# Attention products with v stationary in column groups, and the order of work around them

**Profile.** How to read it: one execution, slowest core, us unless ns; L and a number is a source line. 1 busy time by engine, 2 the same in 40 slices (tenths; PEclk the granted TensorE clock), 3 DMA queues, 4 the chain that set the end, 5 groups by cost and what they waited for, 6 DMA issues and landing times.

```text
span 85.8 us, 1560 instructions; the slowest of 8 cores (83.9 to 85.8 us)
## 1 busy us (share of the span) xinstructions
PE 75.3 (88%) x570; PEld 65.0 (76%) x570; DVE 56.8 (66%) x171; ACT 52.5 (61%) x135; POOL 21.6 (25%) x43
## 2 busy tenths in 40 slices
PE   2968997959987998999999999999999969999900
PEld 1313556845977998989979989999999959999800
DVE  2009984999499699992285565676566675775670
ACT  2401238249573741566797959776977758877730
POOL 6505199800000028060005050000000398200030
PEclk9999999999999999999999999999999999999995
DMA  0969993000000000000000000000000002200001
GB/s 0 160 222 273 273 243 152 8 0 4 0 0 0 0 8 0 0 0 0 0 4 0 0 0 8 0 0 0 0 0 0 8 0 92 92 0 0 0 25 37
DMA packets 1884, 3.44 MB, mean 40 GB/s; under 512 B 339, under 2 KB 1494, under 8 KB 1750
## 3 DMA queue, kind: packets, MB, share of 16 engines
q1 hardware_dynamic: 1590, 3.03, 13.1%
q10 hardware_dynamic: 288, 0.33, 1.1%
HBM read 2.84 MB, written 0.52 MB: 39 GB/s over the span
## 4 chain that ended last, share of the span: by engine, by line
PE 48%; DVE 25%; ACT 11%; DMA 6%; POOL 5%; issue 2%
PE ps L574 12%; PE ps L641 10%; DMA X<-x_in 6%; PE ps L471 4%; POOL rstd L302 3%; ACT tanh_c L399 3%; DVE stats L731 3%; PE ps L587 3%; DVE prob L786 3%; DVE rmax L784 3%; PE ps L593 3%; PE ps L588 3%; ACT prob L375 2%; PE ps L559 2%; DVE xn L755 2%; PE ps L551 2%
## 5 line engine op out<-in xcount | busy, mean ns | idle before, releaser
L574 PE MATMUL ps<-H,W_lstm 128*128 128x128 f32 (+2 forms) x116 | 18.2, 301 | 0.8 <-DVE H L846 0.8
L574 PEld LDWEIGHTS ps<-H,W_lstm 128*128 128x128 f32 x116 | 15.9, 191 | 1.5 <-DVE H L846 1.0
L641 PE MATMUL ps<-h,W_lstm 128*128 128x128 f32 (+2 forms) x96 | 15.4, 304 | 0.0
L641 PEld LDWEIGHTS ps<-h,W_lstm 128*128 128x128 f32 x96 | 13.5, 191 | 0.3
L399 ACT ACTIVATE tanh_c<-cell 128x256 f32<-128x256 f32 (+2 forms) x22 | 7.9, 357 | 6.9 <-DVE cell L838 4.2
L302 POOL TENSOR_TENSOR rstd<-veps,minus_half 128x2 f32<-128x2 f32 x8 | 5.9, 758 | 23.2 <-DVE veps L744 23.2
L393 ACT ACTIVATE gate_i<-ps,half_bias 128x256 f32<-128x256 f32 (+2 forms) x22 | 8.9, 407 | 2.4 <-PE ps L641 1.3
L393 ACT ACTIVATE gate_o<-ps,half_bias 128x256 f32<-128x256 f32 (+2 forms) x22 | 9.3, 421 | 0.0
L393 ACT ACTIVATE gate_g<-ps,bias 128x256 f32<-128x256 f32 (+2 forms) x22 | 9.0, 409 | 0.0
L653 PE MATMUL ps<-warm_bf 128*128 128x512 bf16 x20 | 6.7, 492 | 2.2 <-DVE ones L859 1.6
L339 POOL TENSOR_SCALAR prob<-H 128x128 f32<-128x128 f32 x7 | 2.3, 324 | 25.4 <-DVE H L846 25.4
(11 more groups left out here) (97 smaller groups left out, 148.2 us busy)
## 6 DMA issues: line engine op xcount, KB each, us to landing
W_lstm<-WihT_in SPq DMA_DIRECT2D x1, 1024.0 KB, 8.0
W_lstm<-WhhT_in SPq DMA_DIRECT2D x1, 768.0 KB, 10.3
out<-prob SPq DMA_DIRECT2D x2, 192.0 KB, 1.9
X<-x_in SPq DMA_DIRECT2D x1, 256.0 KB, 6.2
wqkv<-W_qkv_in ACTq DMA_DIRECT2D x1, 192.0 KB, 6.0
X<-x_in ACTq DMA_DIRECT2D x1, 128.0 KB, 5.7
X<-x_in SPq DMA_DIRECT2D x1, 128.0 KB, 5.5
adj_both<-adj_in SPq DMA_DIRECT2D x1, 128.0 KB, 5.8
```

What stands on the lines that cost most here:

```text
L574: l = mm(as_tokens(gate_sums_of(it, gate), it), W_lstm[:, 0, it.p - 1, gate * P:(gate + 1) * P], tokens(it), start=True, stop=it.first)
L641: mm(gate_sums_of(it, gate), W_lstm[:, 1, it.p - 1, gate * P:(gate + 1) * P], before(h2, it), start=False, stop=True).then_inc(gate_sums, 1)
```

**Timings so far.**

| | before |
|---|---|
| time, median of 3 runs | 87.8 us (87.14 to 88.36) |
| the profiled execution's own time | 87.89 us |
| its span on core 5, the slowest | 85.8 us |
| spans of the 8 cores | 83.9 to 85.8 us |
| mean granted TensorE clock of the cores | 0.99 to 1.00 |
| TensorE matmul busy | 75.3 us (88%) |
| VectorE busy | 56.8 us (66%) |
| ScalarE busy | 52.5 us (61%) |
| GpSimd busy | 21.6 us (25%) |
| chain of waits, by engine | TensorE 48%, VectorE 25%, ScalarE 11%, DMA 6%, GpSimd 5% |

**Computes.**

```python
h = relu(layernorm(x))
q, k, v = split(h @ W)                                  # 4 heads of 32
attn = softmax(q @ k.T / sqrt(32) + where(adj == 0, -inf, 0))
x = x + attn @ v
h = relu(layernorm(x))
h = relu(adj @ (h @ Wg0 + bg0))
h = relu(adj @ (h @ Wg1 + bg1))
for p in 1, 2, 3, 4:                                    # windows of p tokens
    h[last token of each window] = lstm_p(window)       # p steps of an LSTM
x = x + h
```

**Modification.** The product with v now keeps v stationary (32 columns of a head, written to 32 partitions of one bank) and streams the transposed probabilities, for all heads of a group at once. Row sums are a second set of products with a stationary matrix `pick` of zeros and ones. Both results are copied to SBUF and transposed back on TensorE. On TensorE the masks and scores of group 1 stand ahead of the first transposes of probabilities, and `value(1)` stands late, into another bank. ScalarE's list is reordered with it. The second split of `hT`, the split of the graph bias and the sum of the LSTM biases go from VectorE to GpSimd. Scaling, residual and the second LayerNorm go by pairs of batch elements, where scaling went by pairs of heads. The diff lacks the declarations of semaphores and constants.

```diff
...
@@ -134,11 +131,14 @@
         hT_lo = by_group("hT_lo", [P, GT], F32R)
         qT = by_group("qT", [P, GT])
         kT = by_group("kT", [P, GT])
-        v_ext = by_group("v_ext", [P, VROW + PV])
+        v_sb = by_group("v_sb", [P, GT])
+        pick = sb("pick", [P, GB * PART])
+        oT = by_group("oT", [P, GT])
+        dT = by_group("dT", [P, P])
         prob = by_group("prob", [P, HEADS, GT])
         probT = by_group("probT", [P, HEADS, GT])
         rmax = by_group("rmax", [P, HEADS, GB])
-        rec = by_group("rec", [P, HEADS, GB])
+        rec = by_group("rec", [P, GB, HEADS])
         att = by_group("att", [P, GB, HEADS, HD])
         adj_r = by_group("adj_r", [P, GB, N])
         warm_bf = sb("warm_bf", [P, BANK], BF16)
@@ -168,6 +168,7 @@
 
         ps = ctx.enter_context(nc.psum_tensor("ps", [P, 8, BANK], F32))
         PRE_T, PRE_Q, PRE_K, PRE_V = 4, 5, 6, 7
+        V_BANK = (PRE_V, S0[0] + 3)
 
         x_loaded = [sem(f"x{g}_loaded") for g in range(GROUPS)]
         x_half_loaded = sem("x0_second_half_loaded")
...
@@ -292,8 +295,10 @@
             pool.wait_ge(pool_chain, 3)
             g_.tensor_copy(ident_bf[:], ident[:]).then_inc(consts, 1)
             g_.memset(bg_rows[:], 0.0).then_inc(bg_zeroed, 1)
-            for g in range(GROUPS):
-                g_.memset(v_ext[g][:], 1.0).then_inc(v_ones, 1)
+            g_.memset(pick[:], 0.0).then_inc(pick_zeroed, 1)
+            pool.wait_ge(pick_zeroed, 1)
+            for b in range(GB):
+                g_.memset(pick[:, b * (PART + 1):b * (PART + 1) + 1], 1.0).then_inc(pick_ready, 1)
 
             def rsqrt(layer, g, half):
 
@@ -313,12 +318,29 @@
                 for half in range(2):
                     rsqrt(0, g, half)
 
-            pool.wait_ge(lstm_w_loaded[0], 16)
-            for p in range(SPLIT):
+            def split_w(p):
                 g_.tensor_scalar(W_hi[:, p], W_lstm[:, 0, p], 1.0, 1.0, ALU.mult, ALU.mult).then_inc(w_hi_ready, 1)
                 pool.wait_ge(w_hi_ready, p + 1)
                 g_.tensor_tensor(W_lo[:, p], W_lstm[:, 0, p], W_hi[:, p].bitcast(F32), ALU.subtract)\
                     .then_inc(w_ready, 1)
+
+            pool.wait_ge(lstm_w_loaded[0], 16)
+            split_w(0)
+            pool.wait_ge(hT_ready, 2)
+            g_.tensor_tensor(hT_lo[1][:], hT[1][:], hT_hi[1][:].bitcast(F32), ALU.subtract).then_inc(hT_lo_ready, 1)
+
+            end = slice(2 * PART, ROWS)
+            pool.wait_ge(bg_loaded, 16 * ROWS // PART)
+            g_.tensor_copy(bg_parts[:], bg_rows[:]).then_inc(bg_hi, 1)
+            pool.wait_ge(bg_hi, 1)
+            g_.tensor_tensor(bg_parts[end], bg_rows[end], bg_parts[end].bitcast(F32), ALU.subtract)\
+                .then_inc(bg_ready, 1)
+            pool.wait_ge(bg_ready, 1)
+            pool.wait_ge(bias_loaded, 16)
+            g_.tensor_tensor(bias[:], lstm_b_sb[:, 0], lstm_b_sb[:, 1], ALU.add).then_inc(bias_summed, 1)
+            pool.wait_ge(bias_summed, 1)
+            g_.tensor_scalar(half_bias[:], bias[:], 0.5, 1.0, ALU.mult, ALU.mult).then_inc(bias_ready, 1)
+            split_w(1)
             for g in range(GROUPS):
                 for half in range(2):
                     rsqrt(1, g, half)
@@ -366,9 +388,7 @@
                 a_.activation(hT[g][:], ps[:, PRE_T, :], ACT.Relu).then_inc(hT_ready, 1)
 
             def read_v(g):
-                act.wait_ge(v_ones, g + 1)
-                read(v_ext[g][:, 0:VROW].rearrange("p (c e) -> p c e", e=VC)[:, :, 0:HD],
-                     ps[:, PRE_V, :].rearrange("p (c d) -> p c d", d=HD), v_done, g + 1, v_ready)
+                read(v_sb[g][:], ps[:, V_BANK[g], :], v_done, g + 1, v_ready)
 
             def exp(g, half):
                 act.wait_ge(shifted, 2 * g + half + 1)
@@ -378,6 +398,10 @@
             def read_probT(g, half):
                 b = S0[g] + half * HALF
                 read(half_of(probT[g], half), ps[:, b:b + HALF, :], probT_done, 2 * g + half + 1, probT_ready)
+
+            def read_oT(g):
+                read(oT[g][:], ps[:, S0[g], :], oT_done, g + 1, oT_ready)
+                read(dT[g][:], ps[:, S0[g] + 1, 0:N], dT_done, g + 1, dT_ready)
 
             def gates(it, some=None):
 
@@ -427,17 +451,19 @@
             read_k(0)
             read_hT(1)
             read_v(0)
-            exp(0, 0)
             read_q(1)
             read_k(1)
-            read_v(1)
+            exp(0, 0)
+            read_probT(0, 0)
             exp(0, 1)
-            read_probT(0, 0)
             read_probT(0, 1)
             exp(1, 0)
+            read_oT(0)
+            read_probT(1, 0)
             exp(1, 1)
-            read_probT(1, 0)
+            read_v(1)
             read_probT(1, 1)
+            read_oT(1)
 
             for stage in (graph_u1, graph_h1, graph_u2, graph_H):
                 for half in range(2):
@@ -498,15 +524,14 @@
 
                 pe.wait_ge(hT_ready, g + 1)
                 for b in range(GB):
-                    l = mm(ps[:, PRE_V, b * D:(b + 1) * D], hT[g][:, b * N:(b + 1) * N], wqkv[:, 2 * D:3 * D],
+                    l = mm(ps[:, V_BANK[g], b * D:(b + 1) * D], hT[g][:, b * N:(b + 1) * N], wqkv[:, 2 * D:3 * D],
                            start=True, stop=True)
                 l.then_inc(v_done, 1)
 
-            def put_mask(g, half):
-
-                for h in heads_of(half):
-                    mm(batches(ps[:, S0[g] + h, :]), ident_bf[:], mask[:].unsqueeze(1).to_broadcast([P, GB, N]),
-                       start=True, stop=False)
+            def put_mask(g, h):
+
+                mm(batches(ps[:, S0[g] + h, :]), ident_bf[:], mask[:].unsqueeze(1).to_broadcast([P, GB, N]),
+                   start=True, stop=False)
 
             def scores(g):
                 for b in range(GB):
@@ -522,15 +547,28 @@
                     l = transposed(ps[:, S0[g] + h, :], prob[g][:, h, :].rearrange("p (b n) -> p b n", b=GB))
                 l.then_inc(probT_done, 1)
 
-            def attend(g, half):
-
-                pe.wait_ge(probT_ready, 2 * g + half + 1)
-                for h in heads_of(half):
-                    for b in range(GB):
-                        c = (b * HEADS + h) * VC
-                        l = mm(ps[:, S0[g] + h, b * PV:(b + 1) * PV], probT[g][:, h, b * N:(b + 1) * N],
-                               v_ext[g][:, c:c + PV], start=True, stop=True)
-                l.then_inc(att_done, 1)
+            def attend(g):
+
+                pe.wait_ge(probT_ready, 2 * g + 2)
+                for b in range(GB):
+                    at = slice(b * N, (b + 1) * N)
+                    for h in range(HEADS):
+                        l = mm(ps[h * HD:(h + 1) * HD, S0[g], at], v_sb[g][:, b * D + h * HD:b * D + (h + 1) * HD],
+                               probT[g][:, h, at], start=True, stop=True)
+                l.then_inc(oT_done, 1)
+                pe.wait_ge(pick_ready, GB)
+                for b in range(GB):
+                    for h in range(HEADS):
+                        l = mm(ps[h * HD:(h + 1) * HD, S0[g] + 1, 0:N], pick[:, b * PART:(b + 1) * PART],
+                               probT[g][:, h, b * N:(b + 1) * N], start=b == 0, stop=b == GB - 1)
+                l.then_inc(dT_done, 1)
+
+            def attend_back(g):
+
+                pe.wait_ge(oT_ready, g + 1)
+                transposed(ps[:, S0[g] + 2, :], batches(oT[g])).then_inc(o_done, 1)
+                pe.wait_ge(dT_ready, g + 1)
+                nc.tensor.transpose(ps[:, S0[g] + 1, P:2 * P], dT[g][:], ident[:]).then_inc(d_done, 1)
 
             def mix_1(g, half):
 
@@ -664,8 +702,8 @@
             pe.wait_ge(adj_loaded, 16)
             mm(ps[0:ROWS, PRE_V, 0:N], ones[:], adjT, start=True, stop=True).then_inc(sums_done, 1)
             pe.wait_ge(mask_ready, 1)
-            put_mask(0, 0)
-            put_mask(0, 1)
+            for h in range(HEADS):
+                put_mask(0, h)
             pe.wait_ge(wqk_ready, 1)
             project(0)
             norm_T(1)
@@ -675,22 +713,25 @@
             pe.wait_ge(sums_ready, 1)
             value(0)
             project(1)
+            pe.wait_ge(hT_ready, 2)
+            put_mask(1, 0)
             pe.wait_ge(v_ready, 1)
+            put_mask(1, 3)
+            pe.wait_ge(q_ready, 2)
+            put_mask(1, 1)
+            pe.wait_ge(k_ready, 2)
+            put_mask(1, 2)
+            scores(1)
+            transpose_prob(0, 0)
+            transpose_prob(0, 1)
+            attend(0)
+            transpose_prob(1, 0)
+            attend_back(0)
             value(1)
-            transpose_prob(0, 0)
-            pe.wait_ge(q_ready, 2)
-            put_mask(1, 0)
-            pe.wait_ge(k_ready, 2)
+            transpose_prob(1, 1)
             pe.wait_ge(v_ready, 2)
-            put_mask(1, 1)
-            scores(1)
-            transpose_prob(0, 1)
-            attend(0, 0)
-            transpose_prob(1, 0)
-            attend(0, 1)
-            transpose_prob(1, 1)
-            attend(1, 0)
-            attend(1, 1)
```

(67 more changed lines are left out.)

**Predicted.** The prediction took one alternating TensorE and ScalarE chain in the attention (exp, transposes, copies, products with v) to set the pace. Reordering delays outweighed 1.4 us saved per group: 87.8 + 2.6 = 90.4 us, range 88.9 to 92.8.

**Outcome.** The kernel now needs 5.5% more time.

The changed kernel takes 92.69 us, the median of four executions, against 88.08 us before: a ratio of 1.0552, 95% interval 1.0431 to 1.0674. It is slower. The 87.8 us from which the prediction started was the median of three executions of the kernel before. Some executions, the longest of the changed kernel with 94.88 us among them, are longer than the others while some cores show a lower clock; the medians count them, and the ratios leave them out.

The account below looks back on a forecast made before the run.

Parts of the forecast that it names:

- the sum: Whole kernel: delays on the attention chain, at full-clock durations, add 2.6 us to 87.8 us, giving 90.4 us.
- exp(0,1) would wait for transposes behind the second group's scores: ScalarE, group 0: exp(0,1) stands behind the read of probT(0,0) and moves from 20.67 to 22.1 us.
- the resulting row of waits: From exp(0,1) at 22.1 us, transposes, reads, attend parts and exp(1,1) follow in a row until 32.9 us.
- both products of a group: TensorE attention: 32 products with v and 32 with pick columns take 2.3 us per group, replacing 3.71 us.
- the delay of group 1's mix: After group 1's normalization: its mix starts 2.5 us late.
- the way from exp(0,1) to the last back transposes: Attention chain of both groups, from exp(0,1) at 22.1 us to the end of group 1's back transposes at 36.0 us.
- the normalization behind them: Group 1, from 36.0 us: some 4.9 us until its first scaled adjacency.
- the column groups overlap: Products with v on TensorE: column groups overlap like the scores' row groups, 1.17 us for 32; otherwise over 5 us worse.
- a delay there passes to the end: Attention chain: from 34.30 us TensorE is on the chain nearly without a gap, so delay reaches the end.
- The strongest way to the other side: Earlier second scores keep ScalarE's softmax dense, TensorE's gaps close, 1.4 us saved per group: 86.4 us; no separate chance.
- GpSimd's new work ends before it is needed: GpSimd: the work newly given to it finishes before its results are needed; no size given.

**Why the prediction was right in direction and short in size.**

**The main cause.** ScalarE copies the first half of the transposed probabilities before it computes the exp of the second half. With the second group's scores ahead of those transposes, TensorE then idles for 2.06 us, its granted clock falls from full (2.4 GHz) to half (1.2 GHz), and the work behind the idle stretch runs at half speed: the first group's 32 products with v took 1.93 us, the second group's, at full clock, 1.08. With the two exps of each group put ahead of the copies, and nothing else changed, the kernel took 87.65 us instead of 92.69, 0.9946 (0.9907 to 0.9985) of the time of before. With only the first of the two swaps it was 1.0097 of before, with only the second 1.0537.

**The account.** The stretch from group 0's scores to group 1's first mix took 24.56 us before and 29.43 us after on core 5, the slowest of both executions. The runs below are each read on one core too, with 4.91 or 4.92 us between the two groups' scores as on core 5 after. With the idle time filled by dummy products it took 26.79 us, so the low clock is 2.64 us. With only exp(0,1) moved ahead of the first copy it took 24.86 us, 1.93 us less again, the idle stretch itself. With exp(1,1) moved as well it took 24.02 us, another 0.84 us less. That last one is 0.54 us below before, which is what remains of the change once ScalarE's order is right: 2.64 + 1.93 + 0.84 - 0.54 = 4.87 us. At full clock such cores agree within 0.02 us. The cores before ran from 24.21 to 24.96 us, so the 0.54 is good to a few tenths only, and on other cores of the changed kernel with the same distance between the scores the low clock was worth as little as 1.3 us; the slowest core sets the time.

**What failed: the sum had no term for the clock.** The prediction forecast 2.6 us more, 90.4 us, from durations all taken at full clock; 4.6 us came. It had foreseen that exp(0,1) would wait for transposes behind the second group's scores, and named the resulting row of waits, but it charged them as waiting time alone and gave the low clock nothing, where it cost 2.64 us. It put exp(0,1) at 22.1 us, and 21.52 was measured; it charged 2.3 us for both products of a group (with v and with the row-sum matrix), and the first group's took 1.93 + 1.71 us on the chain under the low clock. With the idle time filled, the stretch from group 0's scores to group 1's first mix grew by only 26.79 - 24.56 = 2.23 us, against the 2.5 us forecast for the delay of group 1's mix. That near fit is in part luck: in the run with the idle time filled, the way from exp(0,1) to the last back transposes took 13.3 us where 13.9 was forecast, and the normalization behind them 5.4 us where 4.9 was. The rule in the Trainium skill, "TensorE: Matmul & The Clock Gate", section "Part 1: The HAM clock gate", that the engine's clock is gated to 1.2 GHz or released to 2.4 GHz by how busy it has recently been, bears on this. The trace of core 5 agrees: 1.00 while it was busy, 0.50 after the idle time, and 1.00 again after some microseconds of work.

**What held: the column groups overlap.** The prediction took 1.17 us for 32 instructions from the scores, which use four row groups; the products with v in four column groups took 1.08 us at full clock. That is 34 ns per instruction. The eight for group 1's v, with as many moving columns but a stationary matrix that fills the array, took 1.06 us, 133 ns each. The Trainium skill, "TensorEngine Tiling (Array Packing)", section "Theoretical Speedup", gives up to 4x for a dimension of at most 32; no run here has the same products without column groups, so the factor itself is not measured.

**What held: a delay there passes to the end.** From group 1's first mix to the last products it was 41.93 us before and 42.01 us after.

**The strongest way to the other side came about only in part.** The prediction named as its rival that earlier scores and cheaper products could bring 86.4 us, by saving 1.4 us per group. With ScalarE's exps first, the clock high and TensorE's list as changed, 87.65 us came. Group 1's mix still waited 0.72 us for VectorE's scaled adjacency. VectorE can begin on group 1 only after the joint products, two copies and the back transposes, where before it had one half of the heads earlier. With the new attention in the old order the time was that of before (ratio 1.0000, 0.9955 to 1.0045). There group 1's products took 1.88 us instead of 3.54 on TensorE, but from their end to the mix it was 6.19 us instead of 4.93, and they started 0.32 us later: most of what the products save is given back behind them. Which of these pieces takes how much was not run apart.

**A small miss.** The prediction said that GpSimd's new work ends before it is needed. That held on core 5, not on all. On core 1 GpSimd first waited 2.27 us for the LSTM weights to land, then split them and only then the second `hT`, and TensorE idled 1.08 us for that; on core 7 it was 0.62 us. In the run with both exps first this wait was 1.30 us on the slowest core, whose stretch from group 0's scores to group 1's mix took 25.29 us where five other cores took 24.02 or 24.03. No run moved this work back alone.

**Left open.** The order alone, with the old attention, cost 2.07 us by the same measure and 1.0136 (1.0053 to 1.0219) in time, the attention alone nothing, both 4.87 us. The traces show two reasons. The low clock cost less: with the old attention three of eight cores kept their full clock through the same idle stretch of 2.06 us, and took 25.52 or 25.53 us where the profiled core took 26.63, so 1.1 us against 2.64. And the old products start as soon as the first half is copied, where the new ones wait 1.11 us for the second copy. How the rest divides was not tried. No run alternates exp and copy on ScalarE with the first transposes left in their old place, so whether that alone would open the idle stretch isn't shown.

**What to carry to other kernels.**

When one engine alternates between producing for TensorE and copying what TensorE made, put the producing steps of all halves first: the copy of the first half can wait, since TensorE can transpose the second half meanwhile. An idle stretch of 2.06 us on TensorE was followed by half clock on most cores here, though not on all. So where a reordering opens such a stretch, work out the sum with the chain behind it at half clock too, and look at the granted clock in the table by stretches before the durations are believed. Moving a block of TensorE's work earlier cost time here until the list of ScalarE, which feeds the next block, was reordered with it.

**What the runs showed of the hardware.**

On core 5 of the changed kernel the clock fell to half behind one idle stretch of 2.06 us, with dense work ahead of it, and the fall came when the transposes behind it had already started again (the clock averages 0.84 over 22 to 24 us, and they started at 22.62 us). On core 1 of the same execution, which had idled 2.06 us too, the clock was still 1.00 at 30 us and fell at 32, after the later waits. On core 0 it was back at full at 27 us, on core 5 only at 30. With the old attention in the new order, cores 0, 2 and 4 idled the same 2.06 us and kept 1.00 throughout the attention. Waits of 1.1 and 1.2 us alone, without the one of 2.06, left all eight cores at 1.00 between 20 and 40 us in the run with exp(0,1) moved. The cores of one execution of the changed kernel therefore lost different amounts, with mean clocks from 0.949 to 0.981, and the slowest core sets the time.
